# The inverse deviations of two batches in one pass on GpSimd, and a new order of the routing cycles

### What is the reference?

```python
x = x + attention(layernorm(x))          # 16 heads, relative position bias
xf = layernorm(x)                        # (v - mean) / sqrt(var + 1e-5), row by row
shared = gelu(xf @ sw1 + sb1) @ sw2 + sb2
logits = xf @ gate_w.T + expert_bias     # 7 routed experts
topv, topi = top_k(logits, 2)
w = softmax(topv)
routed = sum over the two choices of w * (gelu(xf @ rw1[e] + rb1[e]) @ rw2[e] + rb2[e])
x = x + shared + routed
```

### Which lines change?

Buffers of means, variances and results become wide enough for two batches (the results for four). On GpSimd the inverse deviations of batches i + 1 and i + 2 are computed together, in odd cycles, between the first two and the last two scatters of the second choice of batch i - 1. VectorE handles both residuals at the end of the even cycles, one context product moves ahead of the loop and the others go in pairs to the end of the odd cycles; slots come ahead of shares, and the weight differences are taken in groups. TensorE's second projection of an even cycle goes to its end, and the turning of the shares behind the ranks. SyncE loads two contexts at a time.

```diff
--- before.py
+++ after.py
@@ -160,11 +160,11 @@
         den_early = sb("den_early", [P, DW], F32)
         ctx_sb = sb("ctx_sb", [P, 2, S], F32)
         stats = sb("stats2", [P, TT, 6], F32)
-        mv = sb("mv2", [P, TT, 2], F32)
-        half = sb("half2", [P, TT], F32)
-        rtmp = sb("rtmp2", [P, 2, TT], F32)
-        rstd = sb("rstd2", [P, 2, TT], F32)
-        nbias = sb("nbias", [P, 2, TT], F32)
+        mv = sb("mv2", [P, 2, TT, 2], F32)
+        half = sb("half2", [P, 2, TT], F32)
+        rtmp = sb("rtmp2", [P, 2, 2, TT], F32)
+        rstd = sb("rstd2", [P, 4, TT], F32)
+        nbias = sb("nbias", [P, 4, TT], F32)
         xn_first, x4_ld = sem("xn_first"), sem("x4_ld")
         early = {n: sem(n) for n in "wo_mm x1_add st2 var2 chain2 rstd2d xT2_mm xT2".split()}
         cn_ld, rden_out = [sem("cn_ld0"), sem("cn_ld1")], [sem("rden_out0"), sem("rden_out1")]
@@ -246,7 +246,8 @@
 
 def rsqrt_steps(pool, passed, mv, half, rstd, tmp, chain, count):
 
-    var = mv[:, :, 1]
+    wide = len(mv.shape) == 4
+    var = mv[:, :, :, 1] if wide else mv[:, :, 1]
 
     def link(ins):
         nonlocal count
@@ -605,16 +606,23 @@
         ins.then_inc(s["wo_mm"], 1)
 
 
+def inverses_until(b):
+
+    return b + 1 if b < 2 else 2 + b // 2
+
+
 def add_residual(dve, g, bank, xb, b):
 
-    s, stats, mv = g["early"], g["stats"], g["mv"]
+    s, stats, mv = g["early"], g["stats"], g["mv"][:, b % 2]
     for t2 in range(2):
         dve.wait_ge(s["wo_mm"], 2 * b + t2 + 1)
         dve.tensor_tensor(xb[:, 2 * t2:2 * t2 + 2], bank[:, t2].rearrange("p (u d) -> p u d", u=2),
                           xb[:, 2 * t2:2 * t2 + 2], ALU.add).then_inc(s["x1_add"], 1)
     dve.wait_ge(s["x1_add"], 2 * b + 2)
     if b >= 1:
-        dve.wait_ge(s["rstd2d"], b)
+        dve.wait_ge(s["var2"], 4 * b)
+    if b >= 2:
+        dve.wait_ge(s["rstd2d"], inverses_until(b - 2))
     for t in range(TT):
         dve.bn_stats(stats[:, t], xb[:, t]).then_inc(s["st2"], 1)
     for t in range(TT):
@@ -622,15 +630,18 @@
         dve.bn_aggr(mv[:, t], stats[:, t]).then_inc(s["var2"], 1)
 
 
-def invert_deviation(pool, g, b):
-
-    s, mv, rstd, nbias = g["early"], g["mv"], g["rstd"][:, b % 2], g["nbias"][:, b % 2]
-    pool.wait_ge(s["var2"], 4 * b + 4)
-    _, ins = rsqrt_steps(pool, g["passed"], mv, g["half"][:], rstd, g["rtmp"], s["chain2"], 7 * b)
+def invert_deviation(pool, g, batches):
+
+    s, b, count = g["early"], batches[0], 7 * (inverses_until(batches[0]) - 1)
+    part, rows = slice(b % 2, b % 2 + len(batches)), slice(b % 4, b % 4 + len(batches))
+    mv, rstd, nbias = g["mv"][:, part], g["rstd"][:, rows], g["nbias"][:, rows]
+    half, tmp = g["half"][:, part], g["rtmp"]
+    pool.wait_ge(s["var2"], 4 * batches[-1] + 4)
+    _, ins = rsqrt_steps(pool, g["passed"], mv, half, rstd, tmp[:, :, part], s["chain2"], count)
     ins.then_inc(s["chain2"], 1)
-    pool.wait_ge(s["chain2"], 7 * b + 6)
-    pool.tensor_tensor(nbias, mv[:, :, 0], rstd, ALU.mult).then_inc(s["chain2"], 1)
-    pool.wait_ge(s["chain2"], 7 * b + 7)
+    pool.wait_ge(s["chain2"], count + 6)
+    pool.tensor_tensor(nbias, mv[:, :, :, 0], rstd, ALU.mult).then_inc(s["chain2"], 1)
+    pool.wait_ge(s["chain2"], count + 7)
     pool.tensor_scalar(nbias, nbias, -1.0, None, ALU.mult).then_inc(s["rstd2d"], 1)
 
 
@@ -789,7 +800,7 @@
                         load_max(m + 1)
                 wait_apart(pool, passed, half_made, 1)
                 for b in range(2):
-                    invert_deviation(pool, g, b)
+                    invert_deviation(pool, g, (b,))
 
             @block.vector
             def _(dve):
@@ -1098,9 +1109,10 @@
                 sp.dma_start(den_rows(rden_dram, S, DW, 1), den[:]).then_inc(g["rden_out"][1], 16)
                 sp.wait_ge(g["rden_out"][1], 16)
                 for i in range(B):
-                    if i + 4 < B:
-                        sp.wait_ge(s["wo_mm"], 2 * (i + 2) + 2)
-                        load_context(sp, g, i + 4)
+                    for b in (i + 4, i + 5):
+                        if i % 2 == 0 and b < B:
+                            sp.wait_ge(s["wo_mm"], 2 * (b - 2) + 2)
+                            load_context(sp, g, b)
                     if i == 1:
                         sp.wait_ge(s["u_mm"], 2)
                         sp.dma_start(x1v(BE - 2), g["x_p"][BE - 2]).then_inc(g["x4_ld"], 16)
@@ -1170,25 +1182,28 @@
                 pool.memset(combine[:], 1.0).then_inc(s["consts"], 1)
                 pool.wait_ge(s["consts"], 7 + NE)
 
-                def inverse_deviation(b):
-                    pool.wait_ge(s["xn2"], 4 * (b - 2) + 4)
-                    invert_deviation(pool, g, b)
-
-                def scatter(b, c):
+                def inverse_deviations(pair):
+                    if pair[0] >= 4:
+                        pool.wait_ge(s["xn2"], 4 * (pair[0] - 3) + 4)
+                    invert_deviation(pool, g, pair)
+
+                def scatter(b, c, tokens=range(TT)):
                     if b == 0:
                         pool.wait_ge(pad_out[1], 16)
                     pool.wait_ge(s["slot_done"], b + 1)
                     pool.wait_ge(s["meta_done"], 2 * b + 2)
                     pool.wait_ge(s["xn2"], 4 * b + 4)
-                    for t in range(TT):
+                    for t in tokens:
                         pool.indirect_dma_start(
                             xs_dram[:, :], bass.IndirectOffsetOnAxis(ap=slot_i[:, b, c, t:t + 1], axis=0),
                             xr[:, b % XR, t, c], None).then_inc(scat[b % XR], 16)
 
                 for i in range(B):
-                    if 2 <= i + 1 < B:
-                        inverse_deviation(i + 1)
-                    if i >= 1:
+                    if i % 2 == 1 and i + 2 < B:
+                        scatter(i - 1, 1, range(2))
+                        inverse_deviations((i + 1, i + 2))
+                        scatter(i - 1, 1, range(2, TT))
+                    elif i >= 1:
                         scatter(i - 1, 1)
                     scatter(i, 0)
                 scatter(B - 1, 1)
@@ -1436,30 +1451,30 @@
                 dve.wait_ge(s["b2_split"], 1)
                 dve.scalar_tensor_tensor(out=b2s[:], in0=b2_hi[:], scalar=b2_low[:, 0:1], in1=b2f[:],
                                          op0=ALU.mult, op1=ALU.add).then_inc(s["b2_split"], 1)
+                context(dve, g, 3)
                 dve.wait_ge(s["consts"], 7 + NE)
                 for i in range(B):
-                    if 1 <= i < B - 1:
-                        residual(i + 1)
-                    if i >= 3 and i % 2 == 1:
-                        add((i - 3) // 2)
                     choose(i)
-                    if i < B - 1:
-                        shares_and_places(i)
                     if i == 0:
                         dve.wait_ge(s["den_ld"], 16)
                         dve.reciprocal(den[:], den[:]).then_inc(s["den_inv"], 1)
-                    if i < B - 1:
-                        running(i)
-                        slots(i)
-                    else:
-                        running(i)
-                        slots(i)
-                        shares_and_places(i)
-                    if i + 3 < B:
-                        context(dve, g, i + 3)
-                    if i < NR:
-                        for k in (2 * i, 2 * i + 1):
+                    running(i)
+                    slots(i)
+                    shares_and_places(i)
+                    if i % 2 == 0:
+                        for b in (i + 2, i + 3):
+                            if b < B:
+                                residual(b)
+                    elif i >= 3:
+                        add((i - 3) // 2)
+                    rounded = (2 * i - 2, 2 * i - 1, 2 * i, 2 * i + 1) if i % 2 == 1 else (2 * i, 2 * i + 1)
+                    if i in (1, 3, 5, NR - 1):
+                        for k in rounded:
                             weights_lo(k)
+                    if i % 2 == 1:
+                        for b in (i + 3, i + 4):
+                            if b < B:
+                                context(dve, g, b)
                 tile_table()
                 for b in range(EARLY, TILES_FROM):
                     add(b)
@@ -1495,13 +1510,13 @@
 
                 def normalise(b, copy):
                     if copy == 0:
-                        act.wait_ge(s["rstd2d"], b + 1)
+                        act.wait_ge(s["rstd2d"], inverses_until(b))
                         if b >= XR:
                             act.wait_ge(scat[b % XR], 16 * 2 * TT * (b // XR))
                     xb = x1v(b)
                     for t in range(TT):
-                        act.activation(xr[:, b % XR, t, copy, 0:D], xb[:, t], ACT.Identity, bias=nbias[:, b % 2, t:t + 1],
-                                       scale=rstd[:, b % 2, t:t + 1]).then_inc(s[("xn1", "xn2")[copy]], 1)
```

(27 more changed lines are left out.)

### What does the profiler show before the change?

How to read it: one execution, slowest core, us unless ns; L and a number is a source line. 1 busy time by engine, 2 the same in 40 slices (tenths; PEclk the granted TensorE clock), 3 DMA queues, 4 the chain that set the end, 5 groups by cost and what they waited for, 6 DMA issues and landing times. The chain is left out here.

```text
span 819.1 us, 18303 instructions
## 1 busy us (share of the span) xinstructions
PE 773.4 (94%) x6261; PEld 551.9 (67%) x6261; DVE 619.1 (76%) x1928; ACT 474.8 (58%) x716; POOL 260.6 (32%) x407
## 2 busy tenths in 40 slices
PE   4899989999999999999999999998997999999997
PEld 2677737566566566566565665777765589999974
DVE  4666487889889889888888884477865567777966
ACT  2344404766766766666666667466454267777730
POOL 1222111121121111111111111237777526666650
PEclk9999956999999999999999999988897999999999
DMA  4899883553364343453345284466632545556769
GB/s 117 229 351 360 304 259 109 135 145 100 101 170 137 116 123 106 151 169 101 99 121 152 81 267 136 166 187 206 212 101 85 175 133 165 161 158 208 222 202 355
DMA packets 74763, 140.77 MB, mean 172 GB/s; under 512 B 14651, under 2 KB 34771, under 8 KB 74497
## 3 DMA queue, kind: packets, MB, share of 16 engines
q1 hardware_dynamic: 62996, 116.12, 46.1%
q0 software_dynamic: 9792, 19.54, 7.4%
q10 hardware_dynamic: 1884, 3.97, 1.4%
HBM read 85.71 MB, written 56.78 MB: 174 GB/s over the span
## 5 line engine op out<-in xcount | busy, mean ns | idle before, releaser
L810 DVE CUSTOM_DVE_ANT_0 sums<-pS,near 128x512 bf16<-128x512 f32 x512 | 329.4, 688 | 48.4 <-PE pS L887 40.0
L847 ACT ACTIVATE prob<-pE 128x1024 f32<-128x1024 f32 x256 | 248.6, 1022 | 152.9 <-PE pE L912 152.8
L912 PEld LDWEIGHTS pE<-bandT,place 64*128 64x128 f32 x2048 | 167.4, 190 | 12.6
L912 PE MATMUL pE<-bandT,place 64*128 64x244 f32 (+2 forms) x2048 | 164.4, 272 | 0.0
L887 PE MATMUL pS<-k_st,q_st 48*128 48x512 f32 x512 | 139.0, 478 | 6.1 <-DVE nmax L810 2.5
L887 PEld LDWEIGHTS pS<-k_st,q_st 48*128 48x128 f32 x512 | 62.8, 193 | 115.6 <-DVE nmax L810 87.8
L926 PE MATMUL pC<-prob,v_aug 128*32 128x512 f32 x1024 | 135.7, 604 | 0.0
L904 PE MATMUL pE<-q_st,k_st 62*128 62x512 f32 x512 | 115.7, 407 | 1.4 <-issue 1.4
L1199 POOL DMA_INDIRECT expert_rows<-rb,xr x76 | 83.7, 1101 | 57.1 <-DVE rb L1414 45.5
L1184 POOL DMA_INDIRECT routed_rows<-xr,slot_i x64 | 66.2, 1034 | 32.2 <-issue 31.3
L1733 PE MATMUL pD<-w2p,hT 128*128 x456 | 63.5, 289 | 0.4 <-DVE hT L1407 0.4
(11 more groups left out here) (202 smaller groups left out, 1066.7 us busy)
## 6 DMA issues: line engine op xcount, KB each, us to landing
xr<-routed_rows SPq DMA_DIRECT2D x38, 258.0 KB, 2.9
q_st<-q_parts SPq DMA_DIRECT2D x64, 128.0 KB, 2.7
k_st<-k_parts SPq DMA_DIRECT2D x64, 128.0 KB, 2.9
ctx<-ctx_sb SPq DMA_DIRECT2D x32, 256.0 KB, 2.7
q_parts<-qk SPq DMA_DIRECT2D x14, 512.0 KB, 7.8
k_parts<-qk SPq DMA_DIRECT2D x14, 512.0 KB, 7.4
near<-bias_by_distance SPq DMA_DIRECT2D x16, 448.0 KB, 5.0
xr<-expert_rows SPq DMA_DIRECT2D x14, 512.0 KB, 4.3
```

Of the source, the lines that this page charges most:

```text
L810: dve.tensor_tensor_reduce(sums[:, r % 4], pS[:, unit % PS], near[:, hg % 2, j, lead:lead + S], -1.0, BIG, ALU.add, ALU.min, nmax[:, j, t: ...
L847: act.activation(prob[:, par, 2 * step:2 * step + 2], pE[:, 2 * (step % 2):2 * (step % 2) + 2], ACT.Exp).then_inc(exp_done, 1)
L912: ins = pe.matmul(pE[:, bank + side, a:z], place[rows, half], bandT[rows, (quad // 2) % 2, pair, part, lead:lead + z - a], start=False, st ...
```

### What were the times without the change?

| what | value |
|---|---|
| median of 3 runs | 822.09 us (820.17 to 823.49) |
| profiled execution | 820.95 us, span in the trace 819.1 us |
| TensorE matmul busy | 773.4 us (94%) |
| VectorE busy | 619.1 us (76%) |
| ScalarE busy | 474.8 us (58%) |
| GpSimd busy | 260.6 us (32%) |
| mean granted TensorE clock | 0.958 of full speed |

### What was expected?

GpSimd was taken to set the pace of routing eight batches between 544 and 656 us. Three pairs save 8.3 us, less 1.8 us for the ring of dependences, so 6.5 us remain: 815.6 us, range 811 to 822.

### Did it help?

Slower: a run takes 1.3% more time than it did.

The changed kernel takes 833.33 us as the median of 4 runs against 822.79 us before, a ratio of 1.013 with a 95% interval of 1.0087 to 1.0172. It is slower, by less than 2% but clear of the noise. Ratios are taken over the fast runs alone, so they can differ by some tenths of a per cent from the quotient of two medians. The profiled execution has a span of 827.9 us against 819.1 us.

A forecast was written before the change was run, and what follows sets the result against it.

The forecast's parts named there:

- 6.5 us remain: End of the routing stage: 8.3 us saved on GpSimd less 1.8 us taken off, all of it reaching the end.
- ring of dependences: Routing cycles, pair's inversion to the next: about 27 us, against 25.7 us of GpSimd work and 28.5 us before.
- mostly in the first: First pair of routing: most of the lost gain falls here, where GpSimd stands idle for the second residual.
- The links named: Pair's inversion needs the second batch's residual, one projection and one residual later, then normalising, turning and gate: about 27 us.
- what the wide inversion saves: GpSimd in routing: 3.61 us less 0.84 us for a wider power, 2.77 us a pair, 8.3 us for three.
- the way to the other side: Second batch's residual behind slots and shares: ring 31 us, 2.5 us a pair over before, about 829 us; slower had 0.09.

### Why was the prediction wrong?

The prediction said 815.6 us (811 to 822), faster; the kernel became slower, 833.33 us against 822.79 us, ratio 1.013 (1.0087 to 1.0172).

**The main cause is a moved add in the last cycle.** The prediction held that of what GpSimd saves 6.5 us remain, "all of which reaches the end, since the tile table and TensorE's work in the gap move up with the ranks". This is the step that failed. The gap is the time between the ranks of batch 7, the last ones, and the expert stage. TensorE's work in it doesn't hang on the ranks alone: its first piece, the turn of batch 3's shares, waits for VectorE's add of batch 2's shared rows. Before the change that add came ahead of the choice of batch 7; the change put it behind batch 7's slots and shares. TensorE then stood idle for 3.77 us, ran at half clock for some 3 us, and ended its work in the gap so late that this work, and not the scatters, set the start of the experts. From the last ranks to the first expert product it was 28.30 us, against 22.71 us before the change. With this add moved alone in the kernel before it was 28.35 us, and the time rose from 823.60 to 829.09 us (ratio 1.0093, 1.0047 to 1.0140). With it put back alone in the changed kernel it was 22.75 us, and the ratio fell to 1.0014 (0.9978 to 1.0049). That is 5.6 of the 6.1 us that the change adds between the first gate product and the first expert product (6.9 of 8.5 us in a second trace). The diff showed the move, and the prediction passed over it: it named no consumer of that add.

**The gain went into a longer ring of dependences.** This is a second step that failed, and against the forecast the larger one: the last ranks, which were to come some 6.5 us earlier, came 0.5 us later in one trace and 1.6 us later in another, counted from the first gate product. The prediction set 27 us for the ring from one pair's inversion to the next; it was 31.02 us, more than the 28.5 us of two cycles before, and GpSimd stood idle for some 6 us in it. It stood idle so in the second pair as in the first, not mostly in the first as forecast. The links named were the right ones; the prediction gives no terms for its 27 us, and it says nothing of TensorE's clock.
**Right: what the wide inversion saves.** The prediction gave 2.77 us a pair, from 0.84 us more for the power. Measured, a wide inversion took 4.24 us against two of 3.61 us, which saves 2.98 us a pair; the power took 1.67 us against 1.04 us. GpSimd's load did fall. But with the waits it became a queue that others hold up, and work taken from it no longer moved its last scatter, which came 0.85 us later, counted from the first gate product.

**Half right, by luck: the way to the other side.** The prediction named a ring of 31 us and 829 us for it. The ring came out so, but some 4.8 us of it are TensorE's clock, which that rival didn't name, and it isn't what made the kernel slower. The pair's inversion for batches 6 and 7 started 6.0 us later than batch 6's did before (79.69 us against 73.68 us behind the first gate product). The last two cycles, which have no projection and an inversion already made, gave most of that back, and batch 7's ranks came 0.5 us late. With only the add put back, the kernel was within 0.5% of the kernel before.

**The pairing may lose by itself; the times don't show it.** With six single inversions again and all else as changed, the time from first gate product to first expert product was 129.60 us instead of 134.02 us, though GpSimd had more to do: an even batch was no longer held up for the odd one. But that trace is of the fastest of ten runs, and the median, 831.15 us, ratio 1.0066 (1.0018 to 1.0115), can't be told from that of the changed kernel. The other moves of the change were not run one by one.

### What carries over to other kernels?

Before work is batched on the busiest engine, follow the wait of the first item for the last one's input, and price the engines that stand idle meanwhile at the clock that they will have afterwards. For each operation that a reordering moves back, list who waits for it, above all in the last cycle, where an item that was off the path in every other cycle can start the next stage. When a saving doesn't arrive, look for the wait that has taken its place: here two of them, and with both taken away the kernel was 1.3% faster, though a filler in the kernel before, which was not run, might have won a part of that too.

### What did the runs show that was not expected?

- 3.3 us of matmuls that nobody reads, three times, together with one add put back, brought the kernel from 1.3% slower than before to 1.3% faster.
- The clock doesn't fall only behind idle stretches. In the kernel with 7 filler products TensorE was busy for 3.92 of the 4 us from 584 to 588 us and for all of the next 2 us, and still the granted clock went to 0.50 from 590 to 592 us, in gate and shared products. In the one with 12 products it fell to 0.51 behind the first filler and stayed at 1.00 behind the second. The profiles don't say what set the two apart.
- A wait of 2.62 us, in the kernel with single inversions, left the gate product at 1.85 us (the clock fell from 592 us on, 5 us behind the wait), while one of 3.19 us was followed by 3.42 us.
- The same power on GpSimd took 1.04 us for four columns and 1.67 us for eight, while the sums and products around it took 0.20 us for either width.
